# CIN and top MLP on eight cores: the first chunk picked by TensorE, ids loaded alone, layer 0 of chunks 1 to 3 moved into steps 0 and 1

## The edit

TensorE makes chunk 0's `xrep` and five of its rotations out of `XG` by 24 matmuls with 0/1 matrices (`pick`, loaded from HBM) into PSUM, and ScalarE copies them to SBUF; the scratch still serves chunk 0's other three rotations. The other loads are issued once the ids are there, and the gathers of chunk 1 wait for the last pick. Only layer 0 of chunk 0 stays before step 0; that of chunk 1 comes in slots 6 and 7 of step 0, those of chunks 2 and 3 come in step 1. For chunks 0 and 1, `h` is spread by TensorE with 0/1 matrices into PSUM, and VectorE reads it there; later chunks still use the DMAs. The splits of W1 and W2 move into step 0, and the warm-up multiplies zeros. Steps from 2 on keep their stream.

```diff
 AHEAD = 2
-
-STREAM = [("L1", 0, 0), ("L1", 0, 1), ("L1", 1, 0), ("L1", 1, 1), ("L0", 0, 0), ("L1", 2, 0), ("L1", 2, 1), ("L0", 1, 0),
-          ("L1", 3, 0), ("L1", 3, 1)]
+PICKED = [None, 0, 1, ROT // 2, 2, 3]
+PICKS = len(PICKED)
+W = GATHERS * D
+LAYER1 = [("L1", u, half, 0) for u in range(ROT_PAIRS) for half in range(2)]
+STREAM = LAYER1[0:4] + [("L0", 0, 0, 2)] + LAYER1[4:6] + [("L0", 1, 0, 2)] + LAYER1[6:8]
+FIRST_STREAMS = {0: LAYER1[0:6] + [("L0", 0, 0, 1), ("L0", 1, 0, 1)] + LAYER1[6:8],
+                 1: (LAYER1[0:2] + [("L0", 0, 0, 1), ("L0", 1, 0, 1)] + LAYER1[2:6] + [("L0", 0, 0, 2)] + LAYER1[6:8]
+                     + [("L0", 1, 0, 2)])}
...
-AT_X_MAIN = 9
+AT_X_MAIN = {(0, 7): 1, (1, 4): 2, (1, 11): 3, **{(q, 9): q + AHEAD for q in range(2, NQ - AHEAD)}}
+FIRST_Z0 = {0: 8, 1: 5}
+AT_SPREAD = (0, 8)
...
-WARM_UP = 10
+WARM_UP, WARM_KEEP = 9, 1
+W1_PARTS, W2_PARTS = (0, 1), (0, 7)
...
-PX_AT = {(0, 6): 2, (1, 6): 3, **{(QUAD * k - AHEAD, 8): QUAD - 1 + k for k in range(1, NK)}}
+PX_AT = {(0, 6): 1, (1, 2): 2, (1, 9): 3, **{(QUAD * k - AHEAD, 8): QUAD - 1 + k for k in range(1, NK)}}
...
+        pick_flat = P[:, P_RING - 1, :, :].rearrange("p t n -> p (t n)")[:, 0:PICKS * 128]
+        pick = pick_flat.rearrange("p (k n) -> p k n", n=128)
+        pz0, picked_banks = ps("pz0", [128, 2, T]), ps("picked_banks", [128, 6, T])
+        pz1, pV, pM = (picked_banks[:, 2 * n:2 * n + 2, :] for n in range(3))
+        spread_banks = pV, pM
+        def by_blocks(a):
+            return a.rearrange("p (n c) -> p n c", n=REP)
+        def piece(k, n):
+            if k < QUAD:
+                return picked_banks[:, n, W * k:W * k + W]
+            return picked_banks[:, QUAD + n // 2, 2 * W * (n % 2) + W * (k - QUAD):2 * W * (n % 2) + W * (k - QUAD) + W]
+        second_banks = picked_banks[:, QUAD:6, :].rearrange("p b (n t c) -> p (b n) t c", n=2, c=W)
+        def picked(k):
+            return picked_banks[:, 0:REP, W * k:W * k + W] if k < QUAD else second_banks[:, :, k - QUAD, :]
+        picked_pair = picked_banks[:, 0:REP, W:3 * W].rearrange("p n (t c) -> p t n c", c=W)
+        def copy_of(k):
+            return by_blocks(xrep[:, 0, :] if k == 0 else xrot[:, 0, PICKED[k], :])
...
             sp.dma_start(ids_t[:, :], ids).then_inc(idx_loaded, 16)
-            write_scratch(sp, 0, range(REP // 2))
-            for q in range(AHEAD):
-                load_xrep(q)
-                load_early(q)
-                load_across(q)
+            sp.wait_ge(idx_loaded, 16)
+            sp.dma_start(pick_flat, pick_d).then_inc(pick_loaded, 16)
+            write_scratch(sp, 0, range(REP))
+            sp.dma_start(W1f[:, :, :], w1_d).then_inc(w1f_loaded, 16)
             load_late(0)
+            write_scratch(sp, 1, range(REP))
+            load_xrep(1)
+            load_early(1)
+            load_across(1)
             write_scratch(sp, 2, range(REP))
-            load_late(1)
             load_xrep(2)
             load_early(2)
+            load_across(2)
+            load_late(1)
             load_late(2)
...
+                if q == 1 and g == 0:
+                    pool.wait_ge(pick_done, 3)
...
-                if 2 * x.u < ROT // 2:
-                    dve.wait_ge(early_loaded[x.q % X_RING], turn(x.q, X_RING))
-                else:
+                if 2 * x.u >= ROT // 2:
                     dve.wait_ge(late_loaded[x.q % X_RING], turn(x.q, X_RING))
-                    if x.q < AHEAD:
+                    if x.q in across_loaded:
                         dve.wait_ge(across_loaded[x.q], 16)
-                if x.kind == "L1":
-                    dve.wait_ge(h_loaded[x.q % 2], 32 * (x.q // 2 + 1))
+                if x.q == 0:
+                    dve.wait_ge(copied, PICKS if x.kind == "L1" else (1, 3)[x.u])
+                elif 2 * x.u < ROT // 2:
+                    dve.wait_ge(early_loaded[x.q % X_RING], turn_past_first(x.q, X_RING))
+                if x.kind == "L1" and x.q < len(spread_banks):
+                    dve.wait_ge(h_spread, 2 * x.q + x.half + 1)
+                    other = spread_banks[x.q][:, x.half, :]
+                elif x.kind == "L1":
+                    dve.wait_ge(h_loaded[x.q % 2], 32 * (x.q // 2))
                     other = hrep[:, x.q % 2, x.half, :]
                 else:
-                    dve.wait_ge(xrep_loaded[x.q % XREP_RING], turn(x.q, XREP_RING))
                     other = xrep[:, x.q % XREP_RING, :]
+                    if x.q == 0:
+                        if x.u == 0:
+                            pair = picked_pair
+                            other = by_blocks(other).unsqueeze(1).broadcast_to([128, 2, REP, W])
+                            nc.vector.tensor_tensor(P[:, ring % P_RING, :, :].rearrange("p t (n c) -> p t n c", n=REP),
+                                                    pair, other, ALU.mult).then_inc(made, 1)
+                            return
+                    else:
+                        dve.wait_ge(xrep_loaded[x.q % XREP_RING], turn_past_first(x.q, XREP_RING))
...
+                    if unit == 0:
+                        dve.wait_ge(copied, 1)
+                        nc.vector.tensor_tensor(by_blocks(PX[:, :]), by_blocks(xrep[:, 0, :]), picked(QUAD - 1),
+                                                ALU.mult).then_inc(px_made, 1)
+                        return
...
-            for step in range(-AHEAD, 0):
-                for x in STEPS[step]:
-                    product(x)
-                px_product(step + AHEAD)
-                px_low(step + AHEAD)
-            dve.wait_ge(w_hi, 2)
-            dve.wait_ge(w1f_loaded, 16)
-            nc.vector.tensor_tensor(W1lo[:, :, :], W1f[:, W1_SPLIT:W1_TILES, :], W1hi[:, :, :].bitcast(F32),
-                                    ALU.subtract).then_inc(w_lo, 1)
-            dve.wait_ge(w_hi, 3)
-            dve.wait_ge(w2_loaded, 16)
-            nc.vector.tensor_tensor(W2lo[:, :, :], w2, W2hi[:, :, :].bitcast(F32), ALU.subtract).then_inc(w_lo, 1)
+            product(STEPS[-1][0])
+            px_product(0)
+            product(STEPS[-1][1])
+            px_low(0)
...
+                    if (q, x.at) == W1_PARTS:
+                        w1_low()
+                    if (q, x.at) == W2_PARTS:
+                        w2_low()
...
-                if q >= 1:
-                    act.wait_ge(h_loaded[(q - 1) % 2], 32 * ((q + 1) // 2))
+                if 1 <= q <= len(spread_banks):
+                    act.wait_ge(h_spread, 2 * q)
+                elif q >= 1:
+                    act.wait_ge(h_loaded[(q - 1) % 2], 32 * ((q - 1) // 2))
...
+            act.wait_ge(idx_loaded, 16)
             act.dma_start(hid1[:, :, :].rearrange("p k n -> p (k n)"), w0_d).then_inc(w0_loaded, 16)
             act.dma_start(w0x[:, :, :, :].rearrange("p k t n -> p (k t n)"), w0x_d).then_inc(w0x_loaded, 16)
             act.dma_start(bias[:, :], bias_d).then_inc(bias_loaded, 16)
-            act.dma_start(W1f[:, :, :], w1_d).then_inc(w1f_loaded, 16)
+            act.dma_start(feat[0:H, :], spread_d).then_inc(spread_loaded, 16)
+            act.wait_ge(w0_sum, 2)
+            nc.scalar.copy(W0xhi[:, :, :], w0x_sum[:, :, :]).then_inc(w_hi, 1)
+            act.wait_ge(pick_done, 1)
+            nc.scalar.copy(copy_of(0), picked(0)).then_inc(copied, 1)
+            act.wait_ge(pick_done, 3)
+            for k in (4, 5):
+                nc.scalar.copy(copy_of(k), picked(k)).then_inc(copied, 1)
+            px_high(0)
+            for k in (1, 2, 3):
+                nc.scalar.copy(copy_of(k), picked(k)).then_inc(copied, 1)
+            act.wait_ge(bias_loaded, 16)
+            z0_out(0)
+            act.wait_ge(w1f_loaded, 16)
+            nc.scalar.copy(W1hi[:, :, :], W1f[:, W1_SPLIT:W1_TILES, :]).then_inc(w_hi, 1)
             act.dma_start(w2, w2_d).then_inc(w2_loaded, 16)
             act.dma_start(W2f[:, :], w2_d[0:H, W2_TILES - 1, :]).then_inc(w2f_loaded, 16)
             act.dma_start(ones[:, :], ones_d).then_inc(ones_loaded, 16)
-            act.wait_ge(w0_sum, 2)
-            nc.scalar.copy(W0xhi[:, :, :], w0x_sum[:, :, :]).then_inc(w_hi, 1)
-            write_scratch(act, 0, range(REP // 2, REP))
-            write_scratch(act, 1, range(REP))
-            act.wait_ge(w1f_loaded, 16)
-            nc.scalar.copy(W1hi[:, :, :], W1f[:, W1_SPLIT:W1_TILES, :]).then_inc(w_hi, 1)
-            act.wait_ge(w2_loaded, 16)
-            nc.scalar.copy(W2hi[:, :, :], w2).then_inc(w_hi, 1)
-            act.wait_ge(bias_loaded, 16)
-            for q in range(AHEAD):
-                px_high(q)
-                z0_out(q)
-                spread_h(q)
+            def w2_high():
+                act.wait_ge(w2_loaded, 16)
+                nc.scalar.copy(W2hi[:, :, :], w2).then_inc(w_hi, 1)
...
-                    if 1 <= q < NQ - 1 and x.at == AT_Z0:
+                    if q < NQ - 1 and x.at == FIRST_Z0.get(q, AT_Z0):
                         z0_out(q + 1)
-                        spread_h(q + 1)
```

(149 more changed lines are left out.)

## What the kernel has to compute

```python
# x: (B, 32, 32) gathered; W0: (128, 32*32), W1: (128, 64*32), W2: (1, 64*32)
h = x
for i, (W, b) in enumerate(zip(Ws, bs)):
    z = einsum('bhd,bmd,ohm->bod', h, x, W.reshape(O, H, F))
    z = relu(z + b[None, :, None])
    if i < n_layers - 1:
        h, direct = z[:, :O // 2, :], z[:, O // 2:, :]
    else:
        direct = z
    directs.append(direct)
z = sum(concatenate(directs, axis=1), axis=-1)          # (B, 64 + 64 + 1)
h = concatenate([z, dense_ctx], axis=1)
h = maximum(h @ W_top1 + b_top1, 0)
h = maximum(h @ W_top2 + b_top2, 0)
y = h @ W_top3
```

## The kernel as it stood

| what | value |
|---|---|
| time, median of 3 runs | 351.63 us (351.15 to 351.67) |
| profiled execution: its own time | 352.55 us |
| profiled execution: span of the slowest core (core 5) | 350.6 us |
| spans of the 8 cores | 344.1 to 350.6 us |
| PE busy | 318.8 us (91%) |
| DVE busy | 273.9 us (78%) |
| ACT busy | 117.8 us (34%) |
| POOL busy | 83.7 us (24%) |

### Profiler output for the unedited kernel

How to read it: one execution, slowest core, us unless ns; L and a number is a source line. 1 busy time by engine, 2 the same in 40 slices (tenths; PEclk the granted TensorE clock), 3 DMA queues, 4 the chain that set the end, 5 groups by cost and what they waited for, 6 DMA issues and landing times.

```text
span 350.6 us, 2989 instructions; the slowest of 8 cores (344.1 to 350.6 us)
## 1 busy us (share of the span) xinstructions
PE 318.8 (91%) x940; PEld 171.0 (49%) x940; DVE 273.9 (78%) x267; ACT 117.8 (34%) x166; POOL 83.7 (24%) x68
## 2 busy tenths in 40 slices
PE   1906675999999999999999999999999999999987
PEld 0402232546455455564554555555454546565746
DVE  1121749999898989898989899898989898979410
ACT  1012111252516161626142424443242425264112
POOL 2736256834424343334150000000000000000000
PEclk9967896999999999999999999999999999999996
DMA  7578776885647484848393829271627341120000
GB/s 184 134 191 216 233 252 224 234 238 176 216 167 219 123 270 128 265 115 274 115 300 90 270 80 287 60 259 65 217 94 229 98 141 31 13 47 2 0 0 0
DMA packets 23379, 54.85 MB, mean 156 GB/s; under 512 B 5475, under 2 KB 11188, under 8 KB 19396
## 3 DMA queue, kind: packets, MB, share of 16 engines
q1 hardware_dynamic: 15284, 42.63, 39.2%
q10 hardware_dynamic: 6032, 10.98, 10.0%
q0 software_dynamic: 2048, 1.05, 2.6%
HBM read 44.16 MB, written 2.10 MB: 132 GB/s over the span
## 4 chain that ended last, share of the span: by engine, by line
PE 41%; DVE 31%; issue 10%; DMA 10%; ACT 3%; SPq 2%; ACTq 1%; DVEq 1%
PE pz L694 25%; DVE P L420 19%; DVE Plo L430 8%; DMA x_scratch<-XG 5%; PE pz L689 4%; DMA xrot<-x_scratch 3%; PE pz L685 3%; PE pz L686 3%; DMA w0x<-in_w0x 2%; DVE h L458 1%; ACT h1f_rows L581 1%; ACT h L580 1%; PE pz L784 1%; ACTq L261 1%; SPq L261 1%
## 5 line engine op out<-in xcount | busy, mean ns | idle before, releaser
L420 DVE TENSOR_TENSOR P<-xrot,hrep 128x1024 f32<-128x1024 f32 x128 | 151.8, 1219 | 0.5 <-DMA hrep<-hT_rows 0.5
L694 PE MATMUL pz<-P,W1f 128*128 128x512 f32 x320 | 147.1, 598 | 1.8 <-DVE P L420 1.8
L387 POOL DMA_INDIRECT XG<-in_table,ids_t x64 | 83.5, 1304 | 100.5 <-DVE P L420 87.8
L545 ACT CAST Phi<-P 128x1024 fp32r<-128x1024 f32 x48 | 50.3, 1047 | 149.8 <-DVE P L420 146.9
L694 PEld LDWEIGHTS pz<-P,W1f 128*128 128x128 f32 x320 | 59.9, 191 | 69.2 <-issue 66.2
L694 PE MATMUL pz<-P,W0f 128*128 128x512 f32 x128 | 66.0, 644 | 12.1 <-DVE P L420 12.1
L430 DVE TENSOR_TENSOR Plo<-P,Phi 128x1024 fp32r<-128x1024 f32 x48 | 58.5, 1219 | 6.7 <-ACT Phi L545 6.7
L420 DVE TENSOR_TENSOR P<-xrot,xrep 128x1024 f32<-128x1024 f32 x32 | 38.9, 1219 | 25.7 <-DMA xrot<-x_scratch 25.7
L685 PE MATMUL pz<-Phi,W1lo 128*128 128x512 f32 x96 | 55.6, 580 | 0.0
L694 PEld LDWEIGHTS pz<-P,W0f 128*128 128x128 f32 x128 | 26.1, 205 | 35.5 <-issue 19.6
L689 PE MATMUL pz<-Plo,W1hi 128*128 128x512 f32 x96 | 31.5, 410 | 7.5 <-DVE Plo L430 7.5
(11 more groups left out here) (62 smaller groups left out, 139.0 us busy)
## 6 DMA issues: line engine op xcount, KB each, us to landing
xrot<-x_scratch SPq DMA_DIRECT2D x30, 1024.0 KB, 6.0
hrep<-hT_rows ACTq DMA_DIRECT2D x32, 256.0 KB
xrep<-x_scratch SPq DMA_DIRECT2D x16, 256.0 KB
x_scratch<-XG SPq DMA_DIRECT2D x58, 32.0 KB
xrot<-x_scratch SPq DMA_DIRECT2D x2, 768.0 KB
W1f<-in_w ACTq DMA_DIRECT2D x1, 1024.0 KB
XG<-in_table,ids_t POOLq DMA_INDIRECT x64
XQ<-x_scratch SPq DMA_DIRECT2D x16, 64.0 KB
```

Source lines behind the costliest of these rows:

```text
L387: nc.gpsimd.indirect_dma_start(XG[:, q % XG_RING, D * g:D * g + D], None, table, bass.IndirectOffsetOnAxis(ap=idx[:, n:n + 1], axis=0)).th ...
L420: nc.vector.tensor_tensor(P[:, ring % P_RING, :, :], pair, other.unsqueeze(1).broadcast_to([128, 2, T]), ALU.mult).then_inc(made, 1)
L545: nc.scalar.copy(Phi[:, (x.part - 1) % PART_RING, :, :], whole).then_inc(hi_ready, 1)
L694: last = nc.tensor.matmul(acc, full_w[:, t, :], P[:, (x.n - 1) % P_RING, t, :], start=opens and t == 0, stop=closes and t == 1)
```

## On the chip

The edit cost 4.5% of the run time.

| what | before | after |
|---|---|---|
| time, median of 4 runs | 351.65 us (351.15 to 351.74) | 367.64 us (366.53 to 368.82) |
| ratio to before, 95% interval | | 1.0454 (1.0422 to 1.0487) |
| profiled execution: its own time | 352.55 us | 368.64 us |
| profiled execution: span of the slowest core | 350.6 us | 366.7 us |
| mean granted clock, 8 cores | 0.962 to 0.977 | 0.885 to 0.900 |

What follows compares the result with a forecast made beforehand. TensorE was taken as busy almost to the end once layer 1 of chunk 0 starts, so the serial chain before it counts: 351.6 - 2 - 4.6 - 9.0 - 8.4 + 4.7 + 2.7 + 4 = 339, said as 338 us, range 328 to 347.

Steps and rivals of the forecast that it cites:

- The start: Serial chain before layer 1 of chunk 0, ids to spreading of h: forecast 15.6 us shorter.
- The ids: Loading of the ids at the start, alone instead of beside the weight loads: 2 us less than 5.33 us.
- the spreading by TensorE: From h to layer 1 of chunk 0: 2.7 us in place of 11.75, 9.0 us saved.
- From the gathered rows to `h`: Chunk 0's picks, copy, product, layer 0 and small matmuls: 14.3 us in place of 18.9, 4.6 saved.
- the picks: Before layer 0 of chunk 0: 16 picks, each two weight loads of 191 ns, 6.1 us in all.
- nearly all it saves there should move the end: TensorE is busy almost to the end after layer 1 starts, so nearly all saved before it shortens the run.
- Moved work: Layer 0 of chunk 1 now behind layer 1's start, 4 to 5.4 us, plus spreading its h, 2.7 us.
- a term for a clock that recovers sooner: Lower clock behind the old wait, after layer 1's start: some 2.7 us that should go.
- The waits: After layer 1's start: the 5.7 us wait goes; held chunk 1 gathers add some 4 us in step 0 or 1.
- the old wait of 5.7 us: TensorE's one wait after layer 1's start in the kernel before, expected to go.
- The strongest way to the other side: Chunks 1, 2 and 3 each cost 8.4 us, 25 in place of 4; picks save nothing: 364 us; slower given 0.04.

## Review

### Why the prediction was wrong

I predicted 338 us (328 to 347) where 351.65 stood before; it was 367.64. The main cause: the changed kernel runs TensorE at a granted clock of 0.81 at most from about 20 to 180 us, on some pairs of cores or all, where the slowest core before has 1.00 from about 64 us on. With the warm-up of zeros taken out alone, the clock was 1.00 from 100 us on and the time fell from 367.6 to 356.7 us; with the gathers of chunk 1 let go as well, it fell to 350.0, beside 351.8 for the kernel before. Within the changed kernel's own four runs, the 20 cores with a mean clock of 0.90 or less took at least 360.2 us and the other 12 at most 351.6.

- **The start.** I said that the chain of ids, gather, scratch, layer 0 and spreading would be 15.6 us shorter. It was 20.6: layer 1 started at 23.46 us in place of 44.05. The ids gave 2.7 us (2 forecast), the spreading by TensorE 8.1 (9.0); from the ids to the gathered rows 1.3 were lost, which I had not counted. From the gathered rows to `h` 11.1 were saved and not 4.6. The largest part of that difference, some 3.4 us, is the picks: I priced 16 of them by weight loads of 191 ns one behind another, 6.1 us. All 24 took 2.48 us in 48 passes, 52 ns a pass, though each load still shows 187 ns (48 in a row would be 9.0 us): loads and passes of 32 rows overlap. Layer 0 at the full clock (3.71 us, not 5.4) and a shorter copy and product gave the rest.
- **The step that failed: "nearly all it saves there should move the end".** That took the work behind layer 1's start to run as before. From that start to the end the slowest core took 306.5 us before, 343.2 after the change and 328.9 with the warm-up alone taken out; these are the sums over that stretch, in this order, with the busy time of each engine (PE is TensorE):

```profile
sum 306.55, PE 295.85 PEld 161.47 DVE 260.88 ACT 110.63 POOL 62.80; mean PE 98.62 PEld 53.82 DVE 86.96 ACT 36.88 POOL 20.93
sum 343.24, PE 328.36 PEld 178.05 DVE 266.15 ACT 113.49 POOL 76.95; mean PE 109.45 PEld 59.35 DVE 88.72 ACT 37.83 POOL 25.65
sum 328.92, PE 310.66 PEld 168.43 DVE 265.81 ACT 113.52 POOL 82.13; mean PE 103.55 PEld 56.14 DVE 88.61 ACT 37.84 POOL 27.38
```

The change made it 36.7 us longer: 4.2 of idle time of TensorE and 32.5 of busy time. Moved work is some 6.2 of the 32.5 (layer 0 of chunk 1 with its small matmuls 4.2, spreading 2.0, at full clock); I had 7.4. The other 26 us are slower passes. Of these 17.7 go with the warm-up: without it the same 914 passes took 310.7 us in place of 328.4. Of the last 8.6, 6.9 go when the gathers of chunk 1 are let go too (303.8 us); the mean clock from layer 1's start to 100 us is then 0.95, where it was 0.84 with the gathers held and 0.94 before the change, so they fit a clock that falls behind waits. Without the warm-up the profiled span fell by only 12.1 us, and the median time by 10.9, because layer 1 then started 2.2 us later and waits were 3.4 us longer. The sum had a term for a clock that recovers sooner, and none for one that falls.
- **The waits.** I let the old wait of 5.7 us go and put 4 us of new ones in its place. TensorE's idle time from layer 1's start to 100 us was 11.9 us. Holding the gathers of chunk 1 until the picks were over brought 6.7 us of the time (356.7 to 350.0 when it was taken out, both without warm-up); that the late windows alone brought them is not shown, since most of the idle time that went on core 7 (6.0 of 6.8 us) was a wait for a late step of ScalarE.
- **The strongest way to the other side** that I named came to 364 us: three waits as long as the old one with the clock falling behind each, 25 us in all, and picks that save nothing. That the time came close is luck. The picks saved more than I forecast, there were 11.9 us of waits and not 17, and the clock's fall was of another kind: it held while TensorE was busy 75 us of 75.
- **What the change is worth without both costs** is small: 0.9956 of before (0.9928 to 0.9984), where I forecast 13.6 us. Layer 1 started 11 to 19 us earlier than before, core by core, but about 6 us of work moved behind that start, idle time to 100 us was about 7 us where it had been 2.6 to 5.7, and on cores 4 to 7 the picks stopped for 3.5 to 6 us, for a reason that the trace does not show.

What brings the 0.81 is narrowed, not settled. With a wait put in behind layer 0 of chunk 0, so that TensorE paused for 16 us before layer 1, it still came at 19 to 20 us, so it is not layer 1. Keeping TensorE busy from about 8 to 36 us in the kernel before, with layer 0 at the full clock but no picks and hardly a transfer at 16 to 20 us, did not bring it in 7 of 8 runs, so an early run alone is not enough. By the mean clocks, it came on two or more cores in all 4 runs of the changed kernel and all 4 with that pause, and in 3 of 5 runs with a late warm-up that puts picks and layer 0 at the full clock. Where they went at a slower pace it came in none of 12 runs with the gathers held, and on one pair of cores in 2 of 10 with the gathers let go. So the full clock at picks and layer 0, on eight cores nearly in step (layer 1 starts at 22.3 to 23.6 us on all) and beside some 250 GB/s of transfers, makes it far likelier. That it is the whole cause is not shown, nor which of the parts it takes.

The Trainium skill, on the page "TensorE: Matmul & The Clock Gate", Part 1, tells of a peak-current limiter that takes a whole die to 13/16 of the clock once a third core of it starts dense matmuls, and holds it while the load lasts. The level agrees with the trace: 13/16 is 0.8125, and the rows show 0.81. The rest does not. By the mean clocks, a pair of cores had it without the other pair of its die (0.891 and 0.896 on cores 2 and 3 alone in one run, 0.951 to 0.974 on the rest). It ended at 180 us with TensorE busy 120 us of the next 120, and the kernel before runs 100 to 300 us on eight cores, each busy 198 of the 200 us, at 1.00.

### What to carry to other kernels

Before counting on an earlier start, look at TensorE's granted clock in every stretch and on every core: a warm-up that only made some early work quicker (2.48 for 4.35 us) cost 10.9 us here. A wait put in to keep one transfer free can delay all that follows from it: holding one chunk's gathers for some 9 us cost 6.7 us at the end. And work taken off the path ahead of the start comes back behind it, so count it there first.

### What the runs showed of the hardware

- A granted clock of 0.81 that came at 19 to 20 us and ended near 180 us, both with TensorE busy for most of it and with a pause of 16.5 us in it; by the mean clocks (0.885 to 0.90 over the span) it fell on pairs of cores. Lower mean clocks, 0.81 to 0.87, showed in 1 of 28 runs of the kernel before, there on all four cores of a die; whether that is the same is not shown.
- 48 passes of 32 rows by 128 columns in 2.48 us at a granted clock of 1.00, 52 ns apart, while one weight load shows 187 ns.
- Waits that the trace puts down to a remote releaser, on cores 4 to 7 of the two kernels without a warm-up (12.0 to 16.5 us on ScalarE with the gathers held, 3.5 to 6.0 us on TensorE with them let go), on two cores of die 0 (cores 1 and 3, 12.8 and 10.2 us on ScalarE) in the changed kernel, and on cores 5 and 7 with the short early warm-up (14.2 and 15.8 us) and on core 7 with the late one (13.2 us). They were not explained.
